# Vision tower with eight experts: expert sums added in HBM by accumulating DMAs, gates turned as 64 rows by one matmul

## What was changed

`acc` and its additions on GpSimd are gone. SyncE stores the residual of a group to the output in HBM first (`base`), and GpSimd then issues, for each expert, a DMA that adds `tmp` to the output in HBM. Each such DMA waits until the one before has landed, and VectorE writes a `tmp` buffer again after the DMA of two experts earlier has landed. The loops of SyncE and GpSimd over the groups are unrolled. The gates are laid out expert by expert in `gts`, turned by one fp32 matmul with the identity into 64 rows (expert, tile) of 85 tokens, copied and written to HBM in that form; the bytes in HBM have the same order as before.

```diff
--- before.py
+++ after.py
@@ -161,8 +161,8 @@
         gts = sb("gts", [QC, TILES * E])
         gm = sb("gm", [QC, TILES * 2])
         primer = sb("primer", [1, 1])
-        gt_t = sb("gt_t", [E, T])
-        gate_dram = nc.dram_tensor("gate_scratch", (E, T), F32, kind="Internal").ap()
+        gt_t = sb("gt_t", [E * TILES, QC])
+        gate_dram = nc.dram_tensor("gate_scratch", (E * TILES, QC), F32, kind="Internal").ap()
 
 
         at = [0]
@@ -203,7 +203,7 @@
         tmp = [take(T) for _ in range(2)]
         pt = [take(6 * QC) for _ in range(2)]
         k_wide = take(TILES * 128)[0:QC, :]
-        y32, acc = take(T), take(T)
+        y32 = take(T)
         yh, yl = take(T // 2).bitcast(F16), take(T // 2).bitcast(F16)
         assert at[0] <= AREA, at[0]
 
@@ -240,8 +240,8 @@
         gt_ps, gt_ready, gate_out = map(sem, ("gt_ps", "gt_ready", "gate_out"))
         gate_in = [sem(f"gate_in{n}") for n in range(len(GATE_PARTS))]
         hid_ps_ready, hid_ready, hhi_act, hhi_dve = map(sem, ("hid_ps_ready", "hid_ready", "hhi_act", "hhi_dve"))
-        hlo_ready, chunk_used, tmp_ready, acc_step = map(sem, ("hlo_ready", "chunk_used", "tmp_ready", "acc_step"))
-        half_used, half_ready, out_done = map(sem, ("half_used", "half_ready", "out_done"))
+        hlo_ready, chunk_used, tmp_ready = map(sem, ("hlo_ready", "chunk_used", "tmp_ready"))
+        half_used, half_ready, base_done, out_done = map(sem, ("half_used", "half_ready", "base_done", "out_done"))
         PREP_PE, PREP_ACT, PREP_DVE = 8, 9, 22
 
         def col(n):
@@ -315,23 +315,22 @@
                 if later:
                     sp.wait_ge(tmp_ready, g * E)
                 for n, (e0, e1) in enumerate(GATE_PARTS):
-                    sp.dma_start(gbc[:, e0 * T:e1 * T], gate_dram[e0:e1, :].rearrange("e t -> (e t)")
+                    sp.dma_start(gbc[:, e0 * T:e1 * T], gate_dram[e0 * TILES:e1 * TILES, :].rearrange("r q -> (r q)")
                                  .partition_broadcast(128)).then_inc(gate_in[n], 16)
 
-            def store(g):
-                sp.wait_ge(acc_step, E * (g + 1))
-                sp.dma_start(out[:, bass.ds(g * T, T)], acc).then_inc(out_done, 16)
+            def base(g):
+                sp.wait_ge(h2_ready, g + 1)
+                if g:
+                    sp.wait_ge(out_done, 16 * (E * (g - 1) + 1))
+                sp.dma_start(out[:, g * T:(g + 1) * T], ht[:, g * T:(g + 1) * T]).then_inc(base_done, 16)
 
             sp.wait_ge(conv_done, NP)
             sp.dma_start(staged[2], w2).then_inc(w_in[2], 16)
-            gates(0, later=False)
-            with sp.Fori(1, G - 1) as g:
-                store(g - 1)
-                gates(g)
-            store(G - 2)
-            gates(G - 1)
-            store(G - 1)
-            sp.wait_ge(out_done, 16 * G)
+            for g in range(G):
+                base(g)
+                gates(g, later=g > 0)
+            sp.wait_ge(base_done, 16 * G)
+            sp.wait_ge(out_done, 16 * E * G)
 
 
         @block.gpsimd
@@ -394,20 +393,15 @@
                 for e in range(E):
                     pool.wait_ge(tmp_ready, g * E + e + 1)
                     if e == 0:
-                        if later:
-                            pool.wait_ge(out_done, 16 * g)
-                        pool.tensor_tensor(two(acc), two(tmp[0]), tokens(g), ALU.add).then_inc(acc_step, 1)
-                    else:
-                        pool.wait_ge(acc_step, g * E + e)
-                        pool.tensor_tensor(acc, acc, tmp[e % 2], ALU.add).then_inc(acc_step, 1)
-                        if e == 1 and ahead:
-                            tokens_lo(g + 2)
-
-            weigh(0, later=False)
-            with pool.Fori(1, G - 2) as g:
-                weigh(g)
-            weigh(G - 2, ahead=False)
-            weigh(G - 1, ahead=False)
+                        pool.wait_ge(base_done, 16 * (g + 1))
+                    if e or later:
+                        pool.wait_ge(out_done, 16 * (g * E + e))
+                    pool.dma_start(out[:, g * T:(g + 1) * T], tmp[e % 2], accum_op=ALU.add).then_inc(out_done, 16)
+                    if e == 1 and ahead:
+                        tokens_lo(g + 2)
+
+            for g in range(G):
+                weigh(g, later=g > 0, ahead=g < G - 2)
 
 
         @block.scalar
@@ -820,10 +814,7 @@
             def gates(g, step):
                 if step == "turn":
                     pe.wait_ge(gate_step, 6 * (g + 1))
-                    for t in range(TILES):
-                        b, m = t // NB, t % NB
-                        last = tr(eo_ps[0:E, b, m * QC:(m + 1) * QC], gts[:, t * E:(t + 1) * E], ident[0:QC, 0:QC])
-                    last.then_inc(gt_ps, 1)
+                    mm(eo_ps[0:E * TILES, 0, 0:QC], gts[:, :], ident[0:QC, 0:QC], start=True, stop=True).then_inc(gt_ps, 1)
 
             def attention(g, later, ahead):
                 def graph_of(*steps):
@@ -1190,7 +1181,7 @@
                 dve.wait_ge(gate_step, 6 * g + 4)
                 v.reciprocal(gm[:, 0:TILES], gm[:, TILES:2 * TILES]).then_inc(gate_step, 1)
                 dve.wait_ge(gate_step, 6 * g + 5)
-                v.tensor_tensor(gts[:, :].rearrange("p (t e) -> p t e", e=E), lge3,
+                v.tensor_tensor(gts[:, :].rearrange("p (e t) -> p t e", e=E), lge3,
                                 gm[:, 0:TILES].unsqueeze(2).broadcast_to([QC, TILES, E]),
                                 ALU.mult).then_inc(gate_step, 1)
 
@@ -1199,7 +1190,7 @@
                     dve.wait_ge(gt_ps, g + 1)
                     if later:
                         dve.wait_ge(gate_out, 16 * g)
-                    v.tensor_copy(two(gt_t[:, :]), halves(eo_ps)[0:E]).then_inc(gt_ready, 1)
+                    v.tensor_copy(gt_t[:, :], eo_ps[0:E * TILES, 0, 0:QC]).then_inc(gt_ready, 1)
 
             def experts(g, slot):
 
@@ -1214,28 +1205,28 @@
                     dve.wait_ge(hhi_dve, g * E + slot // CH + 1)
                 v.tensor_tensor(hl[slot % NPART], hid[slot % NHID], hh[slot % NPART], ALU.subtract).then_inc(hlo_ready, 1)
 
-            def weigh(g, e):
+            def weigh(g, e, later):
 
                 dve.wait_ge(half_used, g * E + e + 1)
                 part = [n for n, (e0, e1) in enumerate(GATE_PARTS) if e0 <= e < e1][0]
                 dve.wait_ge(gate_in[part], 16 * (g + 1))
-                if e >= 2:
-                    dve.wait_ge(acc_step, g * E + e - 1)
+                if e >= 2 or later:
+                    dve.wait_ge(out_done, 16 * (g * E + e - 1))
                 for j, done in enumerate((half_ready, tmp_ready)):
                     if j:
                         dve.wait_ge(chunk_used, g * SLOTS + (e + 1) * CH)
                     v.scalar_tensor_tensor(tmp[e % 2][:, j * TH:(j + 1) * TH], eo_ps[:, j, 0:TH], b2_s[:, e:e + 1],
                                            gbc[:, e * T + j * TH:e * T + (j + 1) * TH], ALU.add, ALU.mult).then_inc(done, 1)
 
-            def expert_slot(g, slot):
+            def expert_slot(g, slot, later):
                 if slot >= LAG and (slot - LAG) % CH == CH - 1:
-                    weigh(g, (slot - LAG) // CH)
+                    weigh(g, (slot - LAG) // CH, later)
                 if slot < SLOTS:
                     experts(g, slot)
 
             def ffn(g, successor=True, ahead=True, later=True):
                 for slot in range(SLOTS + LAG):
-                    expert_slot(g, slot)
+                    expert_slot(g, slot, later)
                     for step in steps_in(GATE_SLOTS, slot):
                         gates(g, step, later)
                     if successor:
```

## What the kernel has to compute

```python
# 64 images, 170 tokens each, width 128; 8 experts with 512 hidden features
h = tokens(x)                                  # patch embedding of normed, shifted images, cls token ahead
h = h + graph_conv_projection(layernorm(h))    # called h2 in the kernel
y = causal_attention(layernorm(layernorm(h))) @ Wo
gate = jax.nn.softmax(y @ gate_W + gate_b, axis=-1)
hid = jax.nn.gelu(jnp.einsum('bnd,edf->bnef', y, W1) + b1)
eo = jnp.einsum('bnef,efd->bned', hid, W2) + b2
out = jnp.einsum('bned,bne->bnd', eo, gate)
return h + out
```

## The kernel as it stood

| | before |
|---|---|
| median of 3 runs | 1651.03 us (1650.84 to 1651.89) |
| span of the profiled execution | 1649.7 us |
| mean granted TensorE clock | 0.967 |
| TensorE matmul busy | 1515.6 us, 92% |
| VectorE busy | 1327.7 us, 80% |
| ScalarE busy | 1102.6 us, 67% |
| GpSimd busy | 382.3 us, 23% |
| DMA | 68.88 MB, mean 42 GB/s |

### Its profile

One profiled execution on the slowest core, in us unless ns is written; L12 is line 12 of the kernel. 1 busy time (PEld: TensorE's weight loads), 2 busy tenths in 40 slices (PEclk: granted clock), 3 DMA queues, 4 the chain that ended last, 5 costly groups with the idle time before them and its releaser, 6 DMA issues.

```text
span 1649.7 us, 31405 instructions
## 1 busy us (share of the span) xinstructions
PE 1515.6 (92%) x10875; PEld 1067.9 (65%) x10875; DVE 1327.7 (80%) x2510; ACT 1102.6 (67%) x1849; POOL 382.3 (23%) x213
## 2 busy tenths in 40 slices
PE   6983499999999999999999999999999999999998
PEld 3542376767666676767676666767676767667665
DVE  7994369797978888797979787887878797878766
ACT  2331177777777777777777777777777777777766
POOL 5367002121221212021212112120303121120313
PEclk8995599999999999999999999999999999999979
DMA  5311010010201010200101010102001010101010
GB/s 184 129 48 77 0 67 3 17 61 9 68 8 68 4 72 0 77 0 21 56 8 68 8 68 8 68 0 77 0 29 47 8 68 8 68 8 69 10 69 9
DMA packets 14255, 68.88 MB, mean 42 GB/s; under 512 B 1808, under 2 KB 1808, under 8 KB 11664
## 3 DMA queue, kind: packets, MB, share of 16 engines
q1 hardware_dynamic: 13936, 67.71, 11.1%
q10 hardware_dynamic: 288, 0.77, 0.1%
HBM read 62.56 MB, written 5.92 MB: 42 GB/s over the span
## 4 chain that ended last, share of the span: by engine, by line
PE 61%; DVE 25%; issue 8%; ACT 4%; DVEq 1%; DMA 0%; POOL 0%; POOLq 0%
PE pair L887 18%; PE pair L870 17%; PE pair L669 7%; DVE area L1215 6%; PE pair L815 4%; PE pair L655 3%; DVE root_t L1057 3%; PE pair L773 2%; DVE area L1227 2%; PE pair L788 2%; PE pair L744 2%; ACT area L563 2%; DVE area L1008 2%; PE pair L803 2%; DVE area L1137 2%
## 5 line engine op out<-in xcount | busy, mean ns | idle before, releaser
L1215 DVE TENSOR_TENSOR area<-area 128x680 f16<-128x680 f32 x512 | 516.5, 1014 | 94.2 <-ACT area L568 85.1
L563 ACT ACTIVATE area<-pair,pack_b_sb 128x680 f32<-128x680 f32 x512 | 422.6, 828 | 251.9 <-PE pair L870 249.6
L887 PE MATMUL pair<-area,ws 128*128 128x340 f16 x3072 | 529.0, 307 | 36.4 <-DVE area L1227 32.1
L870 PE MATMUL pair<-area,ws 128*128 128x340 f16 x3072 | 528.7, 308 | 0.0
L887 PEld LDWEIGHTS pair<-area,ws 128*128 128x128 f16 x3072 | 286.3, 97 | 194.7 <-DVE area L1227 61.2
L870 PEld LDWEIGHTS pair<-area,ws 128*128 128x128 f16 x3072 | 297.8, 98 | 143.9
L402 POOL TENSOR_TENSOR area<-area 128x680 f32<-128x680 f32 x112 | 229.1, 2045 | 627.4 <-DVE area L1227 627.4
L568 ACT ACTIVATE area<-pair,pack_b_sb 128x680 f16<-128x680 f32 x384 | 316.2, 823 | 0.0
L399 POOL TENSOR_TENSOR area<-area,ht 128x680 f32<-128x680 f32 x16 | 32.4, 2027 | 538.5 <-DVE area L1227 538.5
L1227 DVE SCALAR_TENSOR_TENSOR area<-pair,pack_b_sb,area 128x340 f32<-128x340 f32 x256 | 133.8, 564 | 26.0 <-PE pair L887 26.0
L534 ACT ACTIVATE area<-pair,nbias,root 85x85 f32<-85x85 f32 (+1 forms) x256 | 112.4, 462 | 17.2 <-DVE nbias L1125 17.2
(11 more groups left out here) (184 smaller groups left out, 1764.3 us busy)
## 6 DMA issues: line engine op xcount, KB each, us to landing
area<-gate_scratch SPq DMA_DIRECT2D x16, 1360.0 KB, 9.9
area<-gate_scratch SPq DMA_DIRECT2D x16, 1020.0 KB, 7.2
area<-cells SPq DMA_DIRECT2D x14, 448.0 KB, 3.5
area<-gate_scratch SPq DMA_DIRECT2D x16, 340.0 KB, 4.3
tower_out<-area SPq DMA_DIRECT2D x16, 340.0 KB, 2.3
area<-cells SPq DMA_DIRECT2D x13, 416.0 KB, 4.2
area<-w SPq DMA_DIRECT2D x1, 2048.0 KB, 10.2
pack_b_sb<-pack_b SPq DMA_DIRECT2D x1, 1044.0 KB, 9.8
```

The costliest lines, as they stand in the source:

```text
L563: nc.scalar.activation(two(hid[slot % NHID]), halves(hid_ps[slot % 2]), ACT.Gelu_apprx_tanh, bias=col(COL_B1 + slot)).then_inc(hid_ready, 1)
L870: last = mm(hid_ps[slot % 2][:, j, 0:TH], lhs[:, w], rhs[:, j * TH:(j + 1) * TH], start=(i == 0), stop=(i == 2))
L887: last = mm(eo_ps[:, j, 0:TH], lhs[:, w], rhs[:, j * TH:(j + 1) * TH], start=(m % CH == 0 and i == 0), stop=(m % CH == CH - 1 and i == 2))
L1215: v.tensor_tensor(hl[slot % NPART], hid[slot % NHID], hh[slot % NPART], ALU.subtract).then_inc(hlo_ready, 1)
```

## On the chip

Faster: a run takes 1.8% less time than it did.

The changed kernel took 1622.05 us (median of 4 runs, 1619.91 to 1623.71) against 1650.97 us for the kernel before: ratio 0.9823, 95% interval 0.9806 to 0.984, so 29 us less.

What follows compares the result with a forecast made beforehand. The prediction took TensorE to bound the kernel where the change acts. Its terms summed as 1651 - 15 (weighing) - 7 (gate turn) - 3 (gate copy) + 2 (end) = 1628 us, range 1612 to 1662 us.

Steps and rivals of the forecast that it cites:

- What bounds the kernel: Where the change acts, TensorE bounds: expert matmul groups almost back to back, output lines waiting 36.4 us, 32.1 for the weighing.
- The additions hold VectorE up: On VectorE, two splits took 3.06 us beside a GpSimd addition of 2.18 us; one undisturbed split takes 0.87 us.
- What TensorE gets of it: At the weighing, 15 us of TensorE's 32.1 us wait go, since a lighter VectorE reaches it earlier.
- The gates: One fp32 matmul for eight transposes saves 7 us in 16 groups; the smaller gate copy saves 3 us of TensorE's wait.
- The end of the kernel: After the last product, an accumulating transfer of about 6 us replaces an addition and a store: 2 us lost.
- The way to the other side: HBM addition chain: hidden while a transfer stays under 7 us; at about 9.5 us, about 1790 us total; slower 0.18.

## Afterwards

### Why the prediction was right

The main cause of the gain is that GpSimd no longer runs 128 additions of 2 us beside VectorE, which held VectorE's instructions up, so that TensorE waited for VectorE's weighing of each expert. With additions of the same size put back on GpSimd, into a buffer that nobody reads, the changed kernel went from 1622.05 us back to 1647.5 us. With the accumulating DMAs alone, the gates turned as before, the kernel took 1633.04 us against 1652.98 us before the change; with the new turning of the gates alone it took 1641.5 us. So about 20 us come from the additions and 11 from the gates; the whole change gave 28.9 us. The clock of TensorE has no part in it: its granted mean was 0.964 to 0.968 of full speed in every run.

Point by point:

- **What bounds the kernel.** The prediction named TensorE, and it is: 92% busy before and 93% after, with 1515.6 and 1510.2 us of matmuls. What an engine beside it gives back counts only where TensorE waits for it.
- **The additions hold VectorE up.** The prediction read this from a pair of splits (VectorE's subtraction that makes the low fp16 part) that took 3.06 us while an addition ran, where one split takes 0.87 us. The runs bear it out: without the additions the split's longest was 869 ns instead of 2289, and with the DMAs alone VectorE's busy time fell from 1327.7 to 1220.9 us; the whole change took it to 1211.2 us, the rest being the smaller copy of the gates. A split that comes while an addition runs ends about 0.7 us after it (before, an addition at 807.05 us for 2.18 us, the pair of splits until 809.95): it waits for the whole addition and is then done at its full speed. The hold works the other way too: an addition that started just behind a split took 2.18 us, and the last one of the kernel before, with VectorE idle, 1.61 us. The Trainium skill, page "SBUF — State Buffer", section "Who interferes with whom", states such a lock: a VectorE instruction with two SBUF inputs and a GpSimd instruction that reads SBUF share a port pair, and the later one blocks until the first is done. The splits of this trace agree.
- **What TensorE gets of it.** The prediction took 15 us off TensorE's 32.1 us wait for the weighing (VectorE's product of an expert's output with its gate). It fell to 11.3 us, so by 20.8 us: the term was 6 us too small, and with it the predicted 1628 us lay 6 us above the measured 1622. No row had given the 15 us; it was a choice. The rest of the wait is what stays with VectorE undisturbed by additions: 27 waits of at most 0.4 us. Most of VectorE's 107 us never reached the end of the kernel. In a group looked at whole, three of its eight expert boundaries left TensorE idle, for 0.42, 0.96 and 0.95 us before, and for 0.43, 0.42 and 0.06 us after; at the others VectorE had time to spare, and its idle time grew instead (that before the split from 94.2 us to 150.2).
- **The gates.** Predicted for one matmul in place of eight transposes, and a copy of 64x85 in place of 8x680: 7 us of TensorE time and 3 us of its wait for the copy, 10 in all. Measured with this part alone: 11.5 us by the medians, interval of the ratio 0.9918 to 0.9951. The trace gives 0.61 us a group, 9.8 us. The two misses inside it nearly cancel: TensorE's turn shrank from 0.75 to 0.36 us, 6.2 us in 16 groups and not 7, and the whole wait of 3.9 us for the copy went, not 3 us of it.
- **The end of the kernel.** Predicted: 2 us lost, with an accumulating transfer of 6 us, a figure that no row gave. It lands in 4.6 us in the median (a plain store of the same bytes in 2.3). But the last one also waits for the one before, as these timelines show, first the end of the kernel before (1227 the weighing, 402 the addition), then that of the kernel after (1218 the weighing, 399 the DMA):

```profile
1644.30 1.05 DVE L1227 SCALAR_TENSOR_TENSOR area<-pair,pack_b_sb,area 128x340 f32<-128x340 f32 x2 [0.70 <-PE pair L887]
1645.43 1.61 POOL L402 TENSOR_TENSOR area<-area 128x680 f32<-128x680 f32 x1 [2.56 <-DVE area L1227]
```

```profile
1611.29 0.85 POOL L399 DMA_DIRECT2D tower_out<-area  x1 [6.09 <-DVE area L1218]
...
1614.21 1.05 DVE L1218 SCALAR_TENSOR_TENSOR area<-pair,pack_b_sb,area 128x340 f32<-128x340 f32 x2 [0.70 <-PE pair L878]
1616.35 0.86 POOL L399 DMA_DIRECT2D tower_out<-area  x1 [4.21 <-DMA tower_out<-area]
```

  From the end of the last weighing to the end of the span it is 1621.9 - 1615.26 = 6.6 us; before it was 1649.7 - 1645.35 = 4.35 us. So 2.3 us are lost there, 1.1 of them in the wait for the DMA ahead. The 2 us came out right in part by luck: the transfer was shorter than assumed, and the wait was not in the sum. With the measured terms (the wait for the weighing, the turn, the wait for the copy, the end) the sum is 20.8 + 6.2 + 3.9 - 2.3 = 28.6 us, against 28.9 us measured.
- **The way to the other side.** The prediction said that the kernel would be slower if the chain of additions in HBM took longer than an expert, given as 7 to 9.5 us. The bound was read a little too wide: within a group the ends of the weighings lie 6.0 to 9.7 us apart in the kernel before and 6.0 to 9.1 us after (at the very end 4.7 and 4.3). A transfer lands 4.6 us after its issue in the median and 6.4 us at most, and only two issues waited for the landing before them, one of these the last. VectorE waited 3.3 us in all for a buffer, and with 112 of the 128 DMAs left out the kernel took 1622.05 us as well. So the condition did not arise. What longer transfers would cost was not tried. The Trainium skill, same page, section "SBUF: two separate sides", warns that GpSimd cannot write the descriptors of its DMAs while VectorE runs an operation in a two-port mode, such as an fp32 copy from SBUF to SBUF. In the kernel after the issue took 847 to 1012 ns, 128 times, but beside it VectorE ran only operations of the kinds TENSOR_TENSOR and SCALAR_TENSOR_TENSOR, never a cast or a copy, so the warning is not put to the test here.

### What to carry to other kernels

An engine that is 23% busy and that nobody waits for can still cost time through the engine it blocks: compare the mean of an operation with its median, and its long ones with what ran on GpSimd. Then count only the waits of the bounding engine that lie behind those long ones; here 107 us of VectorE's busy time were worth about 20 us of the kernel. Work whose result only goes to HBM can be handed to an accumulating DMA, as long as the chain of transfers, each waiting for the last, is faster than the producer; the end of the kernel then pays for the last of them, here 2.3 us.

### What the runs showed of the hardware that was not expected

An accumulating DMA of 340 KB in fp32 into HBM lands 4.3 to 6.4 us after its issue, median 4.6, where a plain store of the same bytes from SyncE takes 2.3 us. How much of the difference is the adding and how much the issue from GpSimd no run separates. GpSimd's part in it is 0.86 us, and this part, unlike an addition, did not lengthen VectorE's splits.

Small instructions are held up like large ones. In the kernel before, line 1057 is a step of the root on 85x8 elements, 0.16 us in the median; beside an addition (line 402) it took 1.59 us and ended just behind it:

```profile
823.22 2.18 POOL L402 TENSOR_TENSOR area<-area 128x680 f32<-128x680 f32 x1 [5.84 <-DVE area L1227]
...
823.83 1.59 DVE L1057 SCALAR_TENSOR_TENSOR root_t<-root 85x8 f32<-85x8 f32 x1
```

What GpSimd still does holds VectorE up as before. Once a group it subtracts the high part from the residual (line 377, now 376). Before the change this held up the int32 step of the root, now it is the step behind it that takes 1.41 us instead of 0.19. First the kernel before, then the kernel after:

```profile
800.09 1.69 POOL L377 TENSOR_TENSOR pack_a_sb<-ht,pack_a_sb 128x680 f16<-128x680 f16 x1 [0.37 <-ACT pack_a_sb L482]
...
800.36 1.45 DVE L1054 TENSOR_SCALAR root<-root_in 85x32 int32<-85x32 int32 x1
```

```profile
788.10 0.17 DVE L1045 TENSOR_SCALAR root<-root_in 85x32 int32<-85x32 int32 x1
788.19 1.48 POOL L376 TENSOR_TENSOR pack_a_sb<-ht,pack_a_sb 128x680 f16<-128x680 f32 x1 [1.45 <-ACT pack_a_sb L476]
...
788.30 1.41 DVE L1048 SCALAR_TENSOR_TENSOR root_t<-root 85x32 f32<-85x32 f32 x1
```

It is so in 14 groups before and 15 after. What it would give to move this subtraction off GpSimd was not tried.
